# One pick of 256 columns for two tiles, and nine tiles whose rows SyncE fetches

## What was changed

One pick now serves two tiles: its matrix has 256 columns, the product writes this tile's bank and a free fourth part of it for the next tile, which ScalarE and VectorE copy out. Tiles 2 to 13 are picked (six picks), tile 14 is not. SyncE fetches feature 25 for nine tiles, not four. It reads the row numbers from SBUF, 32 at a time, and issues two rows after each weight block from the sixth on. The loads of context and pick numbers move to ScalarE. The weight stage has five slots instead of four. Some tensors shrink to make room, and GpSimd's descriptor space goes from 4096 to 2048 bytes.

```diff
-    STAGES = 4
+    STAGES = 5
+    PICK_TO = TILES - 2
-    FETCH_TILES = [5, 8, 11, 14]
-    FETCH_PARTS = [0, 48, 96, P]
-    LOADED = 16
+    FETCH_TILES = [3, 4, 6, 8, 9, 11, 13, 14, LAST]
+    LOADED = 32
+    FETCH_BLOCK = 2
...
+            def load_rows(n, b):
+                at = FETCH_TILES[n]
+                _, rows = nc.values_load_multi_w_load_instructions(
+                    fetch_ids_sb[at:at + 1, b:b + LOADED], engines=[mybir.EngineType.SP], min_val=0, max_val=FETCH_ROWS - 1,
+                    skip_runtime_bounds_check_because="ids are row numbers of the table")
+                return rows
+
+            def fetch_row(number, rows):
+                n, b = number // P, number % P
+                if b == 0 and n >= 2:
                     sp.wait_ge(group_transposed, FETCH_TILES[n - 2] * GROUPS + GROUPS)
+                if b % LOADED == 0:
+                    rows = load_rows(n, b)
+                sp.dma_start(fetched[b:b + 1, n % 2, :], tables[FETCHED][bass.ds(rows[b % LOADED], 1), :]).then_inc(
+                    rows_fetched[n % 2], 16)
+                return rows
...
             for n in range(STAGES, len(STAGED)):
                 load_weight(n)
-
-            sp.wait_ge(w_low_done, len(STAGED))
-            for t in range(PICK_FROM, TILES):
-                load_ctx(t)
-                if t < LAST:
-                    load_pick_ids(t)
-                if (t - 2) // 3 < len(FETCH_TILES):
-                    fetch_rows((t - 2) // 3, (t - 2) % 3)
+                for _ in range(FETCH_BLOCK):
+                    rows = fetch_row(number, rows)
+                    number += 1
+            for number in range(number, len(FETCH_TILES) * P):
+                rows = fetch_row(number, rows)
...
+            def copy_next(t):
+                if t > PICK_FROM:
+                    act.wait_ge(group_used, t * GROUPS)
+                nc.scalar.activation(next_high[:], next_bank_of(t), ACT.Copy).then_inc(next_high_done, 1)
+                act.wait_ge(round_done, t * ROUNDS)
+                nc.scalar.activation(emb[(t + 1) % 2][:, :, PICKED], next_bank_of(t), ACT.Copy).then_inc(next_copied, 1)
...
-            def make_pick(t):
+            def make_pick(t, half):
...
-                nc.vector.tensor_tensor(pick[:], ids_b, rows, ALU.is_equal).then_inc(pick_done, 1)
+                nc.vector.tensor_tensor(pick[:, :, columns], ids_b, rows, ALU.is_equal).then_inc(pick_done, 1)
...
-                if g == GROUPS - 1 and picked_in(t):
-                    pick_rows(t, bank_of(t, g)[:, FEATS - 1, :])
+                if g == GROUPS - 1 and picks_start(t):
+                    pick_rows(t, p_group[ORDER.index((t, g)) % 2][:, FEATS - 1:FEATS + 1, :])
...
-    nc = bacc.Bacc("TRN2", target_bir_lowering=False, num_devices=1, dynamic_dma_scratch_size=4096)
+    nc = bacc.Bacc("TRN2", target_bir_lowering=False, num_devices=1, dynamic_dma_scratch_size=2048)
```

More of the change, by code:

```diff
@@ L58, in dlrm_tower @@
     WRAP = DELTAS
-    WIDE = NF + WRAP
-    STAGES = 4
+    WIDE = NF + WRAP - 1
+    STAGES = 5
     SEQUENCE = [0, 1, 2, 3, 4, 5, 6, "pairs", 7, 8]
@@ L68, in dlrm_tower, with picks_start, picked_before, gathered_feats @@
     PICK_FROM = 2
+    PICK_TO = TILES - 2
     PICK_ROWS = tables[PICKED].shape[0] // PICK_CHUNKS
     assert PICK_ROWS * PICK_CHUNKS == tables[PICKED].shape[0] and PICK_ROWS <= P
-    picked_t = ids_rows.rearrange("(t b) -> t b", b=P)
+    picked_t = ids_rows.rearrange("(t b) -> t b", b=2 * P)
     FETCHED = NF - 2
-    FETCH_TILES = [5, 8, 11, 14]
-    FETCH_PARTS = [0, 48, 96, P]
+    FETCH_TILES = [3, 4, 6, 8, 9, 11, 13, 14, LAST]
     FETCH_ROWS = tables[FETCHED].shape[0]
-    LOADED = 16
+    LOADED = 32
+    FETCH_BLOCK = 2
     def picked_in(t):
-        return PICK_FROM <= t < LAST
-    def gathers_in(t, g):
-        return FEATS - (g == GROUPS - 1) * (picked_in(t) + (t in FETCH_TILES))
+        return PICK_FROM <= t < PICK_TO
+    def picks_start(t):
+        return picked_in(t) and t % 2 == 0
+    def picked_before(t):
+        return picked_in(t) and t % 2 == 1
+    def gathered_feats(t, g):
+        if g < GROUPS - 1:
+            return range(FEATS)
+        return [k for k in range(FEATS) if not (g * FEATS + k == PICKED and picked_in(t))
+                and not (g * FEATS + k == FETCHED and t in FETCH_TILES)]
     ids_t = ids.rearrange("(t p) f -> p t f", p=P)
@@ L111, in later @@
                 return late.enter_context(nc.sbuf_tensor(name, shape, dt))
-            pick = later("pick", [PICK_ROWS, PICK_CHUNKS, P], F32R)
-            pick_ids = [later(f"pick_ids_{k}", [PICK_ROWS, P], I32) for k in range(2)]
+            pick = later("pick", [PICK_ROWS, PICK_CHUNKS, 2 * P], F32R)
+            pick_ids = later("pick_ids", [PICK_ROWS, 2 * P], I32)
             hid2 = later("hid2", [P, HID2], F32)
+        with nc.sbuf_tensor("y_rows", [TILES, P], F32) as y_rows:
+            pass
         stage_room = sb("stage_room", [P, STAGES, HID1])
@@ L119, in dlrm_tower @@
         fetched = sb("fetched", [P, 2, D])
+        next_high = sb("next_high", [P, P], F32R)
+        next_low = sb("next_low", [P, P], F32R)
         table_row_sb = sb("table_row_sb", [PICK_ROWS, PICK_CHUNKS], I32)
         idx = sb("idx", [P, TILES, NF], I32)
+        fetch_ids_sb = sb("fetch_ids_sb", [TILES, P], I32)
         gathered = sb("gathered", [P, RING, FEATS, D])
@@ L141, in dlrm_tower @@
         hid1_high_f32 = hid1_high[:].bitcast(F32)
-        y = sb("y", [P, P])
-        y_rows = sb("y_rows", [TILES, P])
+        y = sb("y", [P, TILES])
         p_hid1 = [pb(f"p_hid1_{k}", [P, HID1]) for k in range(2)]
@@ L156, in dlrm_tower @@
         ctx_loaded = [sem(f"ctx_loaded_{k}") for k in range(2)]
-        pick_ids_loaded = [sem(f"pick_ids_loaded_{k}") for k in range(2)]
+        pick_ids_loaded = sem("pick_ids_loaded")
+        next_high_done = sem("next_high_done")
+        next_copied = sem("next_copied")
+        next_low_done = sem("next_low_done")
+        fetch_ids_loaded = sem("fetch_ids_loaded")
         y_stored = sem("y_stored")
@@ L212, in bank_of, with next_bank_of, feats_in @@
             return p_group[ORDER.index((t, n)) % 2][:, 0:FEATS, :]
+        def next_bank_of(t):
+            return p_group[ORDER.index((t, GROUPS - 1)) % 2][:, FEATS, :]
+        def feats_in(t, g):
+            return FEATS - 1 if g == GROUPS - 1 and picked_before(t) else FEATS
         def occupant_before(t, n):
@@ L226, in diagonals @@
         def diagonals(first, rows):
-            return bass.AP(products, ROWS_Q + first * (ROWS_Q + 1),
+            return bass.AP(products, first * (ROWS_Q + 1),
                            [[WIDE * ROWS_Q, P], [ROWS_Q + 1, rows], [ROWS_Q, DELTAS]])
@@ L259, in load_weight @@
                 sp.dma_start(dst, src).then_inc(w_loaded[slot], 16)
[L261 to L268, removed]
-                    sp.wait_ge(group_transposed, FETCH_TILES[n - 2] * GROUPS + GROUPS)
[L270 to L282, removed]
+            def load_rows(n, b):
[7 more added lines that the diff above has]
+                if b == 0 and n >= 2:
+                    sp.wait_ge(group_transposed, FETCH_TILES[n - 2] * GROUPS + GROUPS)
+                if b % LOADED == 0:
[3 more added lines that the diff above has]
+                return rows
             sp.dma_start(idx[:, 0:1, :], ids_t[:, 0:1, :]).then_inc(ids_loaded[0], 16)
@@ L288, in _ @@
             sp.dma_start(idx[:, 1:TILES, :], ids_t[:, 1:TILES, :]).then_inc(ids_loaded[1], 16)
+            sp.dma_start(fetch_ids_sb[:], fetch_ids.rearrange("(t b) -> t b", b=P)).then_inc(fetch_ids_loaded, 16)
             sp.dma_start(table_row_sb[:], table_row).then_inc(consts_loaded, 16)
             for t in range(2):
-                load_ctx(t)
+                sp.dma_start(ctx_sb[:, t, :], ctx_t[:, t, :]).then_inc(ctx_loaded[t], 16)
             sp.dma_start(b1_sb[:], b1_t).then_inc(consts_loaded, 16)
@@ L294, in _ @@
             sp.dma_start(w3_rows[:], w3.partition_broadcast(P)).then_inc(consts_loaded, 16)
+            sp.wait_ge(fetch_ids_loaded, 16)
+            number, rows = 0, None
             for n in range(STAGES, len(STAGED)):
                 load_weight(n)
-            sp.wait_ge(w_low_done, len(STAGED))
-            for t in range(PICK_FROM, TILES):
-                load_ctx(t)
-                if t < LAST:
-                    load_pick_ids(t)
-                if (t - 2) // 3 < len(FETCH_TILES):
-                    fetch_rows((t - 2) // 3, (t - 2) % 3)
+                for _ in range(FETCH_BLOCK):
[3 more added lines that the diff above has]
+                rows = fetch_row(number, rows)
             sp.wait_ge(y_copied, 1)
@@ L317, in _ @@
                     wait(pool, group_transposed, t * GROUPS + g - RING + 1)
-                    for k in range(gathers_in(t, g)):
+                    for k in gathered_feats(t, g):
                         f = g * FEATS + k
@@ L339, in weight_high, with load_ctx, load_pick_ids @@
```

(74 more changed lines are left out.)

## The program it belongs to

```python
e = stack([tbl_f[ids[:, f]] for f in range(27)], axis=1)        # 2048 x 27 x 128
inter = einsum('bfd,bgd->bfg', e, e)[:, triu_i, triu_j]         # 351 pairs
h = concatenate([e.reshape(2048, -1), inter, dense_ctx], axis=1) # 3823 columns
h = maximum(h @ W_top1 + b_top1, 0)                             # 512
h = maximum(h @ W_top2 + b_top2, 0)                             # 256
y = h @ W_top3                                                  # 1
```

## The kernel as it stood

| | before |
|---|---|
| time, median of 3 runs | 707.44 us |
| the profiled execution | 703.75 us, its span 702.0 us |
| TensorE, matmuls | 584.7 us busy (83%) |
| GpSimd | 408.2 us busy (58%), 415 gathers of 983 ns |
| VectorE, ScalarE | 240.9 us, 246.4 us |
| pick products, L625 and L626 | 104 of 269 ns and 104 of 275 ns |
| rows fetched by SyncE, L276 | 512 |
| granted TensorE clock, mean | 0.91 |

### One profiled run, no edit

The page is one execution under the profiler, slowest core; times in us unless marked ns, Lnnn a source line. Parts: engine busy times, 40 slices in busy tenths (PEclk is TensorE's granted clock), DMA queues, the critical chain, the costliest instruction groups (busy, mean ns, idle before and its releaser), DMA issues.

```text
span 702.0 us, 12647 instructions
## 1 busy us (share of the span) xinstructions
PE 584.7 (83%) x4420; PEld 465.7 (66%) x4420; DVE 240.9 (34%) x491; ACT 246.4 (35%) x488; POOL 408.2 (58%) x419
## 2 busy tenths in 40 slices
PE   1556988989889697996979989797996979999897
PEld 0444766758667476775858767675775867778685
DVE  3333352414224151241513424251241415234255
ACT  4334343324233232333324333332442324243252
POOL 6767565666656466465664756566475666747400
PEclk9969799988989799798988999998898999989999
DMA  7445221111111111111111111111111111111100
GB/s 206 156 133 180 70 65 43 43 50 44 50 36 48 39 44 49 33 47 40 49 47 29 50 44 47 46 48 49 29 51 37 49 44 49 48 35 47 35 1 2
DMA packets 27041, 38.80 MB, mean 55 GB/s; under 512 B 12455, under 2 KB 16504, under 8 KB 26978
## 3 DMA queue, kind: packets, MB, share of 16 engines
q0 software_dynamic: 13280, 27.22, 14.0%
q1 hardware_dynamic: 13698, 10.77, 5.2%
HBM read 37.96 MB, written 0.01 MB: 54 GB/s over the span
## 4 chain that ended last, share of the span: by engine, by line
PE 65%; issue 15%; another core or an unknown queue 9%; ACT 5%; DVE 3%; SPq 2%; DMA 1%; DVEq 0%; ACTq 0%
PE p_hid L668 14%; PE p_hid L669 14%; PE p_hid L670 14%; PE p_prod L735 9%; PE p_group L638 7%; ACT emb L351 3%; PE p_hid_t L700 2%; PE p_group L626 2%; PE p_group L625 2%; ACT emb_high L344 1%; PE p_group L655 1%; DMA w_stage<-w_dense_dram 1%; ACT w_high L339 1%; SPq L259 1%
## 5 line engine op out<-in xcount | busy, mean ns | idle before, releaser
L320 POOL DMA_INDIRECT gathered<-tbl_dram,idx x415 | 408.0, 983 | 254.3 <-issue 102.7
L668 PE MATMUL p_hid<-w_high,emb_high 128*128 128x512 f32 x432 | 194.6, 450 | 2.5 <-issue 2.5
L669 PE MATMUL p_hid<-w_low,emb_high 128*128 128x512 f32 x432 | 180.2, 417 | 3.3 <-issue 3.1
L670 PE MATMUL p_hid<-w_high,emb_low 128*128 128x512 f32 x432 | 178.9, 414 | 2.0 <-issue 2.0
L469 DVE TENSOR_TENSOR emb_low<-p_group,emb_high 128x384 fp32r<-128x384 f32 x144 | 79.1, 556 | 189.6 <-ACT emb L351 139.1
L344 ACT ACTIVATE emb_high<-p_group 128x384 fp32r<-128x384 f32 x144 | 71.2, 494 | 161.6 <-remote 81.2
L477 DVE COPY prod<-p_prod 32x216 f32<-32x216 f32 x124 | 47.4, 382 | 230.1 <-ACT prod L370 195.2
L351 ACT ACTIVATE emb<-p_group 128x384 f32<-128x384 f32 x144 | 124.2, 863 | 0.0
L735 PE MATMUL p_prod<-emb 128*64 128x54 f32 x1984 | 88.2, 235 | 37.6 <-issue 36.6
L735 PEld LDWEIGHTS p_prod<-emb 128*64 128x64 f32 x1984 | 74.6, 147 | 62.8 <-issue 60.3
L638 PE MATMUL p_group<-identity,gathered 128*128 128x128 f32 x415 | 81.1, 304 | 36.6 <-DMA gathered<-tbl_dram,idx 15.7
(11 more groups left out here) (73 smaller groups left out, 382.1 us busy)
## 6 DMA issues: line engine op xcount, KB each, us to landing
fetched<-tbl_dram SPq DMA_DIRECT2D x512, 0.5 KB
w_stage<-w_dense_dram SPq DMA_DIRECT2D x27, 256.0 KB
gathered<-tbl_dram,idx POOLq DMA_INDIRECT x415
pick_ids<-ids_rows_dram SPq DMA_DIRECT2D x13, 62.5 KB
w_stage<-w_pairs_dram SPq DMA_DIRECT2D x3, 252.0 KB
w_stage<-w_dram SPq DMA_DIRECT2D x2, 256.0 KB
w_stage<-tbl_dram SPq DMA_DIRECT2D x2, 250.0 KB
ctx_sb<-ctx_rows_dram SPq DMA_DIRECT2D x16, 13.5 KB
```

What stands on the lines that cost most here:

```text
L320: pool.indirect_dma_start(gathered[:, slot, k, :], None, tables[f], bass.IndirectOffsetOnAxis(ap=idx[:, t, f:f + 1], axis=0),).then_inc(gr ...
L668: nc.tensor.matmul(dst, high, w_high, start=start, stop=False)
L669: nc.tensor.matmul(dst, high, w_low, start=False, stop=False)
L670: return nc.tensor.matmul(dst, low, w_high, start=False, stop=stop)
```

## A guess before measuring

TensorE was taken to bound the kernel between about 100 and 660 us, with SyncE's rows arriving in time. Cheaper picks take 12 us off 707 us, giving 695; 694 us was taken, range 682 to 718.

## On the chip

The kernel now needs 17.0% more time.

The changed kernel takes 824.2 us (median of 10, 819.9 to 829.7), the kernel before 705.2 us (median of 10). The ratio is 1.170, with a 95% interval of 1.165 to 1.175: 119 us slower. The profiled execution took 817.9 us, its span is 816.1 us, and the mean granted TensorE clock is 0.86 where it was 0.91.

A forecast was written before the change was run, and what follows sets the result against it.

The forecast's parts named there:

- the rows keep about 0.47 us: SyncE's row fetches for nine tiles: about 0.47 us a row needed, held likelier than not to be kept or narrowly missed.
- The forecast's own other case: SyncE rows at 0.6 us or more: TensorE waits from tile 9, end near 845 us; slower by over 1%: 0.28.
- the register loads shrink to a quarter or less: SyncE's loads of row numbers between blocks of rows: cost falls to a quarter of the former or less.
- 256 columns cost as much as 128: TensorE's pick products: 0.12 us apart at 256 columns, 0.11 at 128, so 16 for two tiles cost about as for one.
- one pick for two tiles takes 12 us off the path: TensorE's pick products: 208 x 0.112 = 23.3 us before, 96 x 0.118 = 11.3 us after, 12 us off the path.
- The premise: Between about 100 and 660 us TensorE bounds; GpSimd idles 90.7 us on the full ring, so a saved gather gains nothing.
- The rows among the weight blocks: Kernel start, SyncE: some 58 rows go out before the weights are in; no cost was given for them.

## Review

### Why the prediction was wrong

The forecast was 694 us, with 682 to 718; measured were 824. The main cause of the outcome is that SyncE cannot bring rows for nine tiles while GpSimd issues gathers at the kernel's full rate, one every 1.25 us. TensorE waited 123.8 us for them, and with four fetched tiles instead of nine the changed kernel took 713.1 us against 824.2.

**The step that failed: "the rows keep about 0.47 us".** The forecast needed 0.47 us a row and expected it. The trace before gave the other answer: 48 rows in 36.4 us, and with the 4.9 us of register loads among them taken out still 0.66 us a row. The forecast took the stalls of about 0.7 us in them for a consequence of the register loads from DRAM, since they are as long as such a read. The loads now come from SBUF and the stalls are still there: 0.70 us a row with 27 gathers in 40 us, 0.41 us with hardly any. With a third of the gathers from tile 2 on, rows took 0.42 us; with all gathers at a sixteenth of their bytes, 0.63 us. So the stalls come with the rate of GpSimd's gathers, and no change to the loads could remove them. A single gather does not make them: with a third of the gathers, rows issued beside one took 0.42 us too. The 0.66 us was a measurement; the 0.47 us was a wish, worked out from what nine tiles need. The forecast's own other case, 0.6 us or more a row with waits from tile 9 on and an end near 845 us, is what happened, within 21 us: before tile 9 the waits were 2.6 to 7.8 us, at tile 9 the wait was 34.2 us.

**That the register loads shrink to a quarter or less** missed too. Per 128 rows they went from 8 x (1.75 + 1.08) = 22.6 us to 4 x 2.14 = 8.6 us, to 38%. The Trainium skill, "Runtime: NRT & Kernel Launch", section "Instruction fetch mechanics", puts a register load from HBM at about 200 ns a register. This case's traces show 1.75 us for 16, or 0.11 us a register, from DRAM, and 2.14 us for 32, or 0.07 us, from SBUF; the measurement decides, and it also shows that a load from SBUF is not free.

**That 256 columns cost as much as 128** was right. The products start every 0.12 us, where those of 128 columns started every 0.11, and with few gathers a tile with a pick takes 32.7 us and one without 30.7.

**That one pick for two tiles takes 12 us off the path** was not borne out, and its premise was wrong. With four fetched tiles and none of the rows among the weight blocks, the changed kernel took 709.0 us against 701.7 for the kernel before, where this step alone promises 690. Of the gap, the descriptor space, which the forecast had not priced, takes about 10 us: halved in the kernel before, it gave 707.6 against 697.2 us. The rest, some 9 us of 19 with an uncertainty as large, was not isolated; the trace shows where the time went and not why: TensorE is idle 58.0 us before the pair products, where it was 36.6 us, and the smaller descriptor space alone leaves this at 36.8 us. The premise was that TensorE bounds the kernel between 100 and 660 us because GpSimd waits 90.7 us for it, and that a gather saved is worth nothing there. With a third of the gathers TensorE was busy without a gap at clock 1.00 from 129 to 256 us and took 31.7 us for a tile, against 42 to 43 us before. The wait of GpSimd for TensorE is real, but TensorE too loses time when the gathers come at their full rate, so time cut from its work need not come out at the end.

**The rows among the weight blocks** were put at nothing. The changed kernel's first transpose of pair products came 5.7 us late; with four fetched tiles it came at 98.5 us with such rows and at 94.6 us without.

**What 694 us would have needed.** With fixed row addresses, so one instruction a row and no register loads, the kernel with all nine tiles took 693.4 us in one run, and TensorE never waited for rows. That this is the forecast's figure is in part luck. With four fetched tiles no row is late either, and there the rest of the change made the kernel slower (709.0 and 713.1 us against 701.7). What made the difference of 16 to 20 us to the fixed addresses was not isolated.

### What to carry to other kernels

Take the pace of a queue from the stretch of the trace in which it will have to run, with all its stalls, and multiply by the new count before anything else: 1,152 rows at 0.66 us are 760 us, without the loads. A term that has to be better than its measured mean needs a reason that the trace shows, not one of the same length. Before calling an engine the bound because another waits for it, look whether it is busy without gaps at full clock; if not, the bound lies elsewhere in part, and the two may hold up each other.

### What the runs showed of the hardware

- While GpSimd issues indirect gathers at its full rate (0.95 us each, one every 1.25 us), single instructions of SyncE, register arithmetic as well as transfers, take about 0.7 us instead of 0.04 to 0.23. At 27 gathers in 40 us this adds 0.29 us to a row of three instructions. It does not depend on the bytes gathered (0.63 us a row at a sixteenth of them).
- It goes with the rate and not with a gather being under way: with 13 gathers in 40 us, rows issued beside one took 0.42 us. What SyncE and the gathers share is not settled.
- TensorE shows a like step. Between 100 and 660 us the kernel before has 42 starts of products that come 0.6 to 0.85 us after the one before; the kernel with a third of the gathers has none. That both have one cause was not shown.
- Rows issued one by one cost SyncE 0.41 us with an address from a register and 0.29 us with a fixed one, in the median where no gather runs.
- Halving GpSimd's descriptor space from 4096 to 2048 bytes cost 1.4% (0.6 to 2.2%) in a kernel with 415 gathers.
